# Token routing, local steps: the exchanged halves of queries and keys come by a transfer instead of a second projection

## The chip, the cores and the metric

One core of a Trainium2 chip runs the whole program. The metric is the device time of one execution in microseconds (us). The engines run side by side, each through its own queue in order, and wait for each other on semaphores: TensorE (PE, matmuls; PEld is its weight load), VectorE (DVE), ScalarE (ACT), GpSimd (POOL) and SyncE (SP), which here only issues transfers. PSUM is what matmuls write, SBUF is the memory that all engines share.

## What is computed

Four layers, each a cross attention and a feed-forward part, on x of 2 x 512 tokens with 128 features. The change lies in the second layer's feed-forward part, which is a token-routed attention. Its local half is this (cut):

```python
def local_mha(x, ln_g, ln_b, w_qkv, w_lo):
    ...
    qkv = xn @ w_qkv.T
    q, k, v = jnp.split(qkv, 3, axis=-1)
    q, k, v = (sh(q), sh(k), sh(v))            # 16 heads of 64
    ...
    cos, sin = (jnp.cos(freqs), jnp.sin(freqs))
    q = q * cos + rotate_half(q) * sin
    k = k * cos + rotate_half(k) * sin
    ...
    sim = jnp.einsum('bhnqd,bhnkd->bhnqk', bq, bk) * DIM_HEAD ** (-0.5)
    sim = jnp.where(allow[None, None], sim, NEG)
    attn = jax.nn.softmax(sim, axis=-1)
    out = jnp.einsum('bhnqk,bhnkd->bhnqd', attn, bv)
```

`rotate_half` exchanges the two halves of 32 features of a head, with a sign. Windows are of 64 tokens (W), a window sees itself and the one before. Beside it a router picks tokens by 20 rounds of coordinate descent (`coor_descent`) and a top-k, and a second attention runs over the picked tokens (the routed half).

## The kernel before

Everything in float32. The stage is the function `l1f`, once in each engine's program. Queries and keys are held feature by token: 128 partitions are the 2 x 64 features of a pair of heads, columns are tokens.

**Units and steps.** There are 8 local units (a pair of heads each) of 16 steps (2 batches x 8 windows), then 16 routed units of 7 steps. A step is one window: TensorE makes the scores of 128 rows (`score`, L729), VectorE adds the band and takes the minimum of the negated values (`best`, L1707, with its accumulator read), ScalarE takes the exponential (`soft`, L2179), VectorE the reciprocal of the sums (`recip`, L1725, two steps at a time), GpSimd multiplies (`normalise`, L2424), TensorE turns the tile (`turn`, L1058), ScalarE copies it (`turned`, L2202 and L2205), TensorE multiplies by the values (`value`, L729) and ScalarE copies the result (`valued`, L2222). These run 2 to 10 steps behind each other (`BEST_LAG` and so on). At the end of a unit TensorE folds it into the output by four matmuls of 128x512 (`result`). In steps 4 to 59 VectorE and ScalarE also run the descent (L1647 to L1654 and L2243 to L2245), in steps 59 to 105 VectorE runs the top-k (L1668, L1681).

**Projections.** Queries and keys of unit u are projected during unit u-1, in 8 pieces (`proj`): a piece is the queries or the keys of 256 tokens, by two matmuls of 256 columns, one with the weights `q` (or `k`) and one with the weights in exchanged order `qr` (or `kr`). Both land in one bank of PSUM, and two banks take turns. VectorE multiplies the bank by cosine and sine (`rope`, L1691) into one of two tiles of 128x512 in SBUF (`ropes`); GpSimd adds the two halves of the tile into the unit's queries (two adds of 64x256, L2409, since queries stand block-diagonally in `qbd`; L2410 is the no-op that signals them) or keys (one of 128x256, L2413, `kk`). A score of a new batch waits for the adds.

**What sets the order.** `l1f_schedule` writes one list of half-blocks, two steps to a block, and every engine walks it and takes its own items. `START_AT`, `SECOND_AT` and `PIECES_AT` say at which step of unit 0 or of the unit before a piece is projected (`None`: ahead of step 0), `LOCAL_READ_LAG` how many steps later VectorE reads it (2), `ADD_LAG` when GpSimd adds (3). The waits of `slot_free` keep a bank until its reader is done. SyncE has no work between the expert weights of layer 0 and the last layer.

## Time and profile before

| | |
|---|---|
| median of 3 runs | 773.6 us (771.26 to 775.39) |
| profiled execution | 771.23 us, span of its instructions 769.3 us |
| mean granted clock of TensorE | 0.965 of full speed |
| TensorE busy | 676.9 us, 88% of the span |
| VectorE busy | 416.2 us, 54% |
| ScalarE busy | 388.3 us, 50% |
| GpSimd busy | 328.7 us, 43% |

The shares are means over the whole span with stages of different limits; how much an engine is busy in a stage is read from the table by stretches. A line number is that of the kernel before; L729 is the helper through which nearly all matmuls go, so its groups are told apart by their tiles. A float32 matmul shows as two records. In the timeline a row merges equal instructions (x2, x4), its time runs from the first start to the last end, and the idle time before it stands in brackets with what ended it. Times of one row are of one profiled execution.

### The profile page before, as it was taken

What the parts mean: (1) busy time and instruction counts of PE and PEld (TensorE: products, weight loads), DVE (VectorE), ACT (ScalarE), POOL (GpSimd) and SP (SyncE); (2) the same over time, 40 slices, a digit from 0 to 9 for tenths busy, and PEclk for the clock granted to TensorE, in tenths of its full rate; (3) what the DMA queues carried; (4) which work ended last, traced back from release to release, by engine and by line L of the source; (5) the groups of instructions that cost most, each with busy time, mean ns of one, the idle gap of its engine ahead of it and who ended that gap; (6) DMA issues with size and microseconds to landing.
All of it is one profiled execution on the core that took longest, in us unless ns stands there. A gap on an engine that the chain in (4) does not pass through costs nothing.

```text
span 769.3 us, 13503 instructions
## 1 busy us (share of the span) xinstructions
PE 676.9 (88%) x4397; PEld 494.6 (64%) x4397; DVE 416.2 (54%) x1218; ACT 388.3 (50%) x1206; POOL 328.7 (43%) x519
## 2 busy tenths in 40 slices
PE   6998899988897789999999899999999899868872
PEld 3554344444465577778887689898888654457772
DVE  3663979857625577787887444544434252361112
ACT  3555344445544356776554465555556444524541
POOL 0000234310001288888888256767667200006761
PEclk9999999999999899999999999999999999979997
DMA  9910111100000000000000000000000000026873
GB/s 376 407 56 1 56 55 55 55 1 1 3 1 1 1 0 1 2 2 1 2 1 1 2 1 1 2 2 2 2 1 2 0 1 0 2 99 229 255 250 109
DMA packets 11173, 39.17 MB, mean 51 GB/s; under 512 B 2032, under 2 KB 4088, under 8 KB 10464
## 3 DMA queue, kind: packets, MB, share of 16 engines
q1 hardware_dynamic: 9632, 35.29, 12.5%
q0 software_dynamic: 1472, 3.02, 1.4%
q8 instruction: 36, 0.59, 0.3%
q14 instruction: 33, 0.27, 0.1%
HBM read 34.93 MB, written 3.38 MB: 50 GB/s over the span
## 4 chain that ended last, share of the span: by engine, by line
PE 65%; DVE 12%; POOL 7%; ACT 7%; issue 5%; DMA 3%; SPq 0%; DVEq 0%; POOLq 0%; ACTq 0%
PE ps L729 59%; PE ps L1058 3%; POOL arena L2409 2%; PE ps L841 2%; POOL arena L2424 2%; DMA arena<-token_rows,index 2%; DVE arena L1492 1%; DVE small L1491 1%; ACT ln L2061 1%; ACT ln L2062 1%; POOL ln L2424 1%; POOL arena L2413 1%; ACT arena L2092 1%; ACT arena L2179 1%; ACT arena L2101 1%
## 5 line engine op out<-in xcount | busy, mean ns | idle before, releaser
L729 PE MATMUL ps<-arena 128*128 128x128 f32 (+8 forms) x1028 | 125.0, 321 | 24.0 <-DVE arena L2012 7.9
L729 PEld LDWEIGHTS ps<-arena 128*128 128x128 f32 (+4 forms) x1028 | 98.6, 172 | 49.7 <-issue 12.5
L2424 POOL TENSOR_SCALAR arena<-arena,small 128x128 f32<-128x128 f32 (+1 forms) x160 | 92.3, 588 | 54.6 <-DVE small L1725 52.0
L729 PE MATMUL ps<-arena,w_1f 128*128 128x128 f32 (+3 forms) x416 | 93.4, 359 | 1.5 <-ACT arena L2224 1.0
L2385 POOL TENSOR_TENSOR arena<-arena 128x512 f32<-128x512 f32 x18 | 28.8, 1598 | 131.2 <-DVE arena L1574 131.2
L729 PEld LDWEIGHTS ps<-arena,w_1f 128*128 128x128 f32 (+1 forms) x416 | 65.0, 192 | 19.2 <-issue 14.6
L729 PE MATMUL ps<-y,shared_w 128*128 128x512 f32 x148 | 68.8, 608 | 1.9 <-DVE arena L1546 1.3
L729 PE MATMUL ps<-y,w_1f 128*128 128x256 f32 x256 | 67.0, 388 | 2.1 <-DVE ln L1691 2.1
L2458 POOL DMA_INDIRECT arena<-token_rows,index x23 | 22.4, 973 | 94.2 <-issue 92.4
L1691 DVE TENSOR_TENSOR ln<-ps,const 128x512 f32<-128x512 f32 x64 | 44.0, 687 | 30.9 <-PE ps L729 15.6
L2424 POOL TENSOR_SCALAR ln<-ln,small 128x128 f32<-128x128 f32 (+1 forms) x80 | 46.6, 594 | 22.6 <-DVE small L1725 21.0
L2409 POOL TENSOR_TENSOR arena<-ln 64x256 f32<-64x256 f32 x64 | 47.0, 735 | 15.9 <-DVE ln L1691 13.1
L729 PEld LDWEIGHTS ps<-y,shared_w 128*128 128x128 f32 x148 | 28.3, 194 | 38.2 <-issue 34.9
L729 PEld LDWEIGHTS ps<-y,w_1f 128*128 128x128 f32 x256 | 45.2, 194 | 10.1 <-DVE ln L1691 3.3
L2179 ACT ACTIVATE arena<-w_1x,small 128x128 f32<-128x128 f32 (+1 forms) x86 | 33.2, 389 | 33.5 <-DVE small L1707 33.4
L2345 ACT ACTIVATE arena<-ps,arena 128x128 f32<-128x128 f32 x92 | 26.2, 370 | 41.5 <-PE ps L729 41.5
L2391 POOL MEMSET arena<- 128x2048 f32 x2 | 3.5, 1804 | 85.6 <-DVE y L1439 85.6
L2224 ACT ACTIVATE arena<-ps 128x256 f32<-128x256 f32 x48 | 18.4, 382 | 40.7 <-PE ps L729 40.4
L1491 DVE TENSOR_REDUCE small<-ps 128x8 f32<-128x616 f32 x32 | 25.3, 792 | 21.8 <-PE ps L729 21.8
L2222 ACT ACTIVATE arena<-ps 128x256 f32<-128x256 f32 x64 | 24.0, 375 | 25.8 <-PE ps L729 25.7
L729 PE MATMUL ps<-shared_w,arena 128*128 128x128 f32 (+1 forms) x224 | 35.0, 279 | 2.2 <-ACT ps L2190 2.2
L1058 PE MATMUL ps<-const,arena 128*128 128x128 f32 (+1 forms) x160 | 31.5, 278 | 4.9 <-POOL arena L2424 1.7
(328 smaller groups left out, 1472.2 us busy)
## 6 DMA issues: line engine op xcount, KB each, us to landing
arena<-in_L SPq DMA_DIRECT2D x23, 514.0 KB, 4.9
w_1f<-in_L1f SPq DMA_DIRECT2D x1, 7168.0 KB, 29.6
arena<-expert_weights SPq DMA_DIRECT2D x8, 512.0 KB, 3.6
shared_w<-in_L SPq DMA_DIRECT2D x1, 2884.0 KB, 13.7
const<-in_const SPq DMA_DIRECT2D x1, 1437.0 KB
token_rows<-z SPq DMA_DIRECT2D x5, 256.0 KB, 2.6
null_sel<-in_null_sel SPq DMA_DIRECT2D x1, 1024.0 KB, 31.6
w_h<-in_hash SPq DMA_DIRECT2D x1, 1024.0 KB, 34.8
```

Source lines behind the costliest of these rows:

```text
L729: return nc.tensor.matmul(o, l, r, start=start, stop=stop, skip_group_check=True)
L1058: nc.tensor.transpose(ps[0:m, 6, i % 2 * 128:(i % 2 + 1) * 128], p_t[i % PROBS][:, c0:c0 + m], ident)\
L1491: link(V.tensor_reduce(m[:, g, :], src[:, g], AX.X, ALU.max))
L1691: V.tensor_tensor(ropes[r % 2], slot(PROJ_NO[u, piece]), C("rope")[:, piece % 2 * S:(piece % 2 + 1) * S], ALU.mult)\
L2179: A(o, src, ACT.Exp, bias=negmax[:, i % 8:i % 8 + 1], scale=scale, accum_out=psums[:, i % 8:i % 8 + 1]).then_inc(f1["exp"], 1)
L2222: last = A(dst, src.rearrange("p (w h q) -> p w h q", w=2, q=W), ACT.Identity)
L2224: last = A(mixed[u % 2][:, w * 128:(w + 2) * 128], src, ACT.Identity)
L2345: A(hidden[j % UP_RING][:, f * 128:(f + 1) * 128], ps[:, j % UP_RING, f * 128:(f + 1) * 128], ACT.Gelu_apprx_tanh, bias=staged[j % WEIGHTS ...
L2385: P.tensor_tensor(act_sb[k % 3], lg[j], sg[j], ALU.mult).then_inc(m0["wg"], 1)
L2409: link(P.tensor_tensor(dst, x[0], x[1], ALU.add))
L2424: P.tensor_scalar(p[:, c0:c0 + m], p[:, c0:c0 + m], r, None, ALU.mult).then_inc(f1["nrm"], 1)
L2458: P.indirect_dma_start(fetched[j % ROWS_AHEAD], None, token_rows[:, :], bass.IndirectOffsetOnAxis(ap=index[:, j:j + 1], axis=0))\
```

## The change

A piece becomes the queries or the keys of one batch, 512 tokens, projected once by one matmul of 512 columns; the weights `qr` and `kr` go. ScalarE copies the bank to SBUF (`local`, tile `plain`). SyncE then moves it by four transfers of 32 partitions x 512 into a second tile (`swapped`), each group of 32 partitions to its neighbour's place. VectorE multiplies `swapped` by the sine and `plain` by the cosine, each in place and as a step of its own (`scale`), and GpSimd adds the two tiles in two parts of 256 tokens. There are three such pairs of tiles: two in columns ahead of the weights in `w_1f` (the tile keeps its size), one in the old `ropes`. A piece is read one step after its projection, scaled from the fourth and added from the fifth; from unit 1 on the second part of each stands one and two steps later. ScalarE is now the reader that frees the bank.

```diff
-ROPE_PIECES = LOCAL_PIECES = 8
+ROPE_PIECES = LOCAL_PIECES = 4
 QS = S // 2
+ROPE_RING = 3
+BEFORE_W = 2 * 2 * S
...
-START_AT = [None, None, None, None, 0, 1, 2, 4]
-SECOND_AT = [5, 6, 7, 9, 10, 11, 13, 15]
-PIECES_AT = [1, 3, 5, 7, 9, 11, 13, 15]
+START_AT = [None, None, 0, 1]
+SECOND_AT = [3, 6, 9, 12]
+PIECES_AT = [0, 4, 8, 12]
...
-LOCAL_READ_LAG, ADD_LAG, ROUTED_READ_LAG = 2, 3, 1
+READ_LAG, SCALE_LAG, ADD_LAG = 1, 4, 5
...
+        if local:
+            for part in range(2):
+                later = part if which[0] else 0
+                half_blocks[at + SCALE_LAG + later].append((0, "scale", *which, part))
+                half_blocks[at + ADD_LAG + 2 * later].append((0, "add", *which, part))
...
+            for k in range(ROPE_PIECES * LOCAL_UNITS):
+                sp.wait_ge(*read_out(PROJ_NO[k // ROPE_PIECES, k % ROPE_PIECES]))
+                if k >= 1:
+                    sp.wait_ge(f1["swapped"], 16 * 4 * k)
+                for r in range(4):
+                    sp.dma_start(swapped[k % ROPE_RING][r * 32:(r + 1) * 32, :],
+                                 plain[k % ROPE_RING][(r ^ 1) * 32:(r ^ 1) * 32 + 32, :]).then_inc(f1["swapped"], 16)
...
-                        mm(slot(n)[:, 0:QS], WF(q)[:, f], tokens)
-                        mm(slot(n)[:, QS:S], WF(r)[:, f], tokens).then_inc(f1["proj"], 1)
+                        mm(slot(n), WF("qk"[piece % 2])[:, f], half(y, piece // 2)).then_inc(f1["proj"], 1)
...
-                    V.tensor_tensor(ropes[r % 2], slot(PROJ_NO[u, piece]),
-                                    C("rope")[:, piece % 2 * S:(piece % 2 + 1) * S], ALU.mult)\
-                        .then_inc(f1["projc"], 1)
+                def scale(u, piece, part):
+
+                    k = ROPE_PIECES * u + piece
+                    if part == 0:
+                        dve.wait_ge(f1["swapped"], 16 * 4 * (k + 1))
+                    t = (swapped, plain)[part][k % ROPE_RING]
+                    V.tensor_tensor(t, t, C("rope")[:, (1 - part) * S:(2 - part) * S], ALU.mult).then_inc(f1["scale"], 1)
...
+                def local(u, piece):
+
+                    k = ROPE_PIECES * u + piece
+                    act.wait_ge(f1["proj"], projected_no(u, piece))
+                    if k >= ROPE_RING:
+                        act.wait_ge(f1["rope"], 2 * (k - ROPE_RING + 1))
+                    A(plain[k % ROPE_RING], slot(PROJ_NO[u, piece]), ACT.Identity).then_inc(f1["projca"], 1)
```

On VectorE, ahead of step 0, stand in the kernel before four multiplications (L1691) and then the first reductions (L1707):

```order
L1637 TENSOR_SCALAR arena<-arena 60x448 [waits dve_link]
L1691 TENSOR_TENSOR ln<-ps,const 128x512 [waits f1_proj,f1_cds]
L1691 TENSOR_TENSOR ln<-ps,const 128x512 [waits f1_proj]
L1691 TENSOR_TENSOR ln<-ps,const 128x512 [waits f1_rope,f1_proj] x2
L1707 ISA w_1x,small<-ps,const 128x64 [waits f1_score]
```

In the changed kernel the scalings of two pieces stand there (L1702), which wait for the transfers, and the next two pieces come between the second and third pair of reductions (L1716):

```order
L1648 TENSOR_SCALAR arena<-arena 60x448 [waits dve_link]
L1702 TENSOR_TENSOR w_1f<-w_1f,const 128x512 [waits f1_swapped,f1_cds]
L1702 TENSOR_TENSOR w_1f<-w_1f,const 128x512
L1702 TENSOR_TENSOR w_1f<-w_1f,const 128x512 [waits f1_swapped]
L1702 TENSOR_TENSOR w_1f<-w_1f,const 128x512
L1716 ISA w_1x,small<-ps,const 128x64 [waits f1_score]
```

The source of each has moved from PSUM (`ps`) to SBUF (`w_1f`), and there is one wait to a pair.

Further on, in unit 3, VectorE's rows of the kernel before (descent L1647 to L1654, reciprocal L1725, reductions L1707) hold one multiplication to two steps:

```order
L1691 TENSOR_TENSOR ln<-ps,const 128x512 [waits f1_rope,f1_proj]
L1647 SCALAR_TENSOR_TENSOR small<-small 60x1
L1650 SCALAR_TENSOR_TENSOR small<-small 60x1 [waits f1_cdl,dve_link]
L1653 TENSOR_TENSOR small<-small 60x1 [waits dve_link]
L1654 TENSOR_SCALAR arena<-arena,small 60x448 [waits dve_link]
L1725 RECIPROCAL small<-small 128x2 [waits f1_nrm,f1_exp]
L1707 ISA w_1x,small<-ps,const 128x128 [waits f1_exp,f1_score]
```

The changed kernel has two scalings in a row there, and none in the next two steps:

```order
L1702 TENSOR_TENSOR w_1f<-w_1f,const 128x512 [waits f1_swapped]
L1702 TENSOR_TENSOR w_1f<-w_1f,const 128x512
L1658 SCALAR_TENSOR_TENSOR small<-small 60x1
L1661 SCALAR_TENSOR_TENSOR small<-small 60x1 [waits f1_cdl,dve_link]
L1664 TENSOR_TENSOR small<-small 60x1 [waits dve_link]
L1665 TENSOR_SCALAR arena<-arena,small 60x448 [waits dve_link]
L1734 RECIPROCAL small<-small 128x2 [waits f1_nrm,f1_exp]
```

GpSimd's adds keep their number and sizes, and move from one wait to each piece of 256 tokens to one wait to each of 512.

On SyncE, after the eight rows of layer 0, the kernel before goes on to the last layer (`token_rows`):

```order
L691 DMA arena<-expert_weights 128x1024
L691 DMA arena<-expert_weights 128x1024 [waits m0_hw] x6
L701 DMA token_rows<-z 128x512 [waits r3_act]
L701 DMA token_rows<-z 128x512
L704 DMA token_rows<-z 128x512
```

The changed kernel has 32 groups of four transfers between the two, each group behind ScalarE's copy and the group before:

```order
L698 DMA arena<-expert_weights 128x1024
L698 DMA arena<-expert_weights 128x1024 [waits m0_hw] x6
L707 DMA w_1f<-w_1f 32x512 [waits f1_projca]
L707 DMA w_1f<-w_1f 32x512 x3
L707 DMA w_1f<-w_1f 32x512 [waits f1_swapped,f1_projca]
L707 DMA w_1f<-w_1f 32x512 x3
```

Nothing else was in SyncE's way in this stretch before.

## Rows read from the trace of the kernel before

**Rows 1.** The page's part 1: busy us, share of the span and instructions.

```profile
PE 676.9 (88%) x4397; PEld 494.6 (64%) x4397; DVE 416.2 (54%) x1218; ACT 388.3 (50%) x1206; POOL 328.7 (43%) x519
```

**Rows 2.** Busy time by stretches: start:end, length, engines, granted clock, DMA share, GB/s.

```profile
core 0: us, PE busy (x) PEld busy (x) DVE busy (x) ACT busy (x) POOL busy (x), PEclk, DMA share, GB/s
264.60:288.00 23.40, 20.68 (x110) 17.52 (x110) 15.14 (x63) 11.70 (x50) 17.51 (x27) 0.93 0.00 1
300.00:322.30 22.30, 20.65 (x122) 16.76 (x121) 16.67 (x73) 15.15 (x67) 18.43 (x30) 1.00 0.01 1
...
364.60:384.90 20.30, 20.30 (x122) 16.89 (x123) 16.63 (x67) 11.70 (x50) 17.63 (x29) 1.00 0.01 2
```

**Rows 3.** The chain that ended last, in order of time: start, us, what.

```profile
300.58 1.18 POOL arena L2424 x2
...
369.93 1.76 PE ps L729 x12
```

**Rows 4.** Groups by line, 258:450: busy us, mean ns, idle before.

```profile
L729 PE MATMUL ps<-y,w_1f 128*128 128x256 f32 x256 | 67.0, 388 | 2.1 <-DVE ln L1691 2.1
...
L1691 DVE TENSOR_TENSOR ln<-ps,const 128x512 f32<-128x512 f32 x64 | 44.0, 687 | 30.9 <-PE ps L729 15.6 <-POOLq L2410 14.6
```

**Rows 5.** Timeline of VectorE and GpSimd in layer 0's feed-forward part.

```profile
85.82 0.75 DVE L1562 SCALAR_TENSOR_TENSOR arena<-ps,bias,arena 128x512 f32<-128x512 f32 x1
...
107.07 0.68 DVE L1590 TENSOR_TENSOR arena<-arena 128x512 f32<-128x512 f32 x1
...
85.99 1.27 POOL L2385 TENSOR_TENSOR arena<-arena 128x512 f32<-128x512 f32 x1 [85.55 <-DVE arena L1574]
...
107.23 1.65 POOL L2385 TENSOR_TENSOR arena<-arena 128x512 f32<-128x512 f32 x1 [2.64 <-DVE arena L1574]
```

**Rows 6.** Timeline of VectorE and GpSimd in the first routed unit.

```profile
455.25 1.02 DVE L1831 TENSOR_TENSOR w_1f<-const,arena 128x384 f32<-128x384 f32 x2
...
455.30 1.47 POOL L2431 TENSOR_SCALAR ln<-const,arena,small 128x32 f32<-128x32 f32 x2
...
457.76 0.70 POOL L2431 TENSOR_SCALAR ln<-const,arena,small 128x32 f32<-128x32 f32 x2
```

**Rows 7.** Timeline of VectorE and GpSimd beside the memset.

```profile
296.34 1.54 DVE L1654 TENSOR_SCALAR arena<-arena,small 60x448 f32<-60x448 f32 x1
...
296.05 1.59 POOL L2439 MEMSET shared_w<- 128x1792 f32 x1
```

**Rows 8.** A wait in 300:322.3 (us, times, longest), and GpSimd's timeline.

```profile
POOL arena L2424 <- DVE small L1725: 2.1, 2, 1.5
...
396.45 1.18 POOL L2424 TENSOR_SCALAR arena<-arena,small 128x128 f32<-128x128 f32 x2 [0.17 <-POOL arena L2409]
```

**Rows 9.** A ScalarE group, transfer issues with us to landing, SyncE's timeline.

```profile
L2279 ACT ACTIVATE shared_w<-ps 128x512 f32<-128x512 f32 x2 | 1.1, 610 | 0.0
...
token_rows<-z SPq DMA_DIRECT2D x5, 256.0 KB, 2.6
ln<-place_rows SPq DMA_DIRECT2D x4, 256.0 KB, 3.3
...
758.57 1.76 SPq L716 DMA_DIRECT2D ln<-place_rows x4
```

**Rows 10.** Timeline of the stage's start: TensorE, then GpSimd and VectorE.

```profile
257.62 3.88 PE L729 MATMUL ps<-y,w_1f 128*128 128x256 f32 x16
264.59 0.68 PE L729 MATMUL ps<-arena 128*128 128x64 f32 x4 [3.09 <-POOL arena L2413]
265.11 3.26 PE L729 MATMUL ps<-y,w_1f 128*128 128x256 f32 x8
...
270.27 1.89 PE L729 MATMUL ps<-y,w_1f 128*128 128x256 f32 x8
...
262.93 1.52 POOL L2413 TENSOR_TENSOR arena<-ln 128x256 f32<-128x256 f32 x2
...
291.21 0.20 DVE L1707 CUSTOM_DVE_ANT_0 w_1x<-ps,const 128x64 f32<-128x64 f32 x1
```

More of the change, by code:

```diff
@@ L218, in l1f_schedule, with piece @@
     before = []
-    def piece(at, kind, which, lag):
+    def piece(at, kind, which, local=False):
         if at is None:
             before.extend([(kind, *which), ("read", *which)])
-            if lag == LOCAL_READ_LAG:
-                before.append(("add", *which))
+            before.extend((x, *which, part) for x in ("scale", "add") for part in range(2))
             return
         half_blocks[at].append((1, kind, *which))
-        half_blocks[at + lag].append((0, "read", *which))
-        if lag == LOCAL_READ_LAG:
-            half_blocks[at + ADD_LAG].append((0, "add", *which))
+        half_blocks[at + READ_LAG].append((0, "read", *which))
+        if local:
[3 more added lines that the diff above has]
+                half_blocks[at + ADD_LAG + 2 * later].append((0, "add", *which, part))
     for u in range(LOCAL_UNITS):
@@ L234, in l1f_schedule @@
         for p, at in enumerate([START_AT, SECOND_AT][u] if u < 2 else PIECES_AT):
-            piece(None if at is None else first + at, "proj", (u, p), LOCAL_READ_LAG)
+            piece(None if at is None else first + at, "proj", (u, p), True)
     last = UNIT_FIRST[LOCAL_UNITS - 1]
@@ L241, in l1f_schedule @@
             at = UNIT_FIRST[u - 1] + (FIRST_ROUTED_AT if u == LOCAL_UNITS else ROUTED_PIECES_AT)[p]
-            piece(at, "proj", (u, p), ROUTED_READ_LAG)
+            piece(at, "proj", (u, p))
     hot = 0
@@ L314, in reader @@
         return {"gather": "scalar", "cib": "scalar", "flip": "vector", "nulls": "vector", "resflip": "vector"}[piece]
-    return "vector" if u < LOCAL_UNITS or piece == 1 else "scalar"
+    return "vector" if u >= LOCAL_UNITS and piece == 1 else "scalar"
 READ_OUT = [(reader(*x), sum(reader(*p) == reader(*x) for p in PIECES[:i + 1])) for i, x in enumerate(PIECES)]
@@ L551, in build @@
         m3 = {k: sem(f"m3_{k}") for k in ("tp", "tc", "up", "gelu", "dn", "ev")}
-        f1 = {k: sem(f"f1_{k}") for k in ("rs", "xq", "xk", "cds", "proj", "projc", "rope", "score", "max", "exp", "rec",
+        f1 = {k: sem(f"f1_{k}") for k in ("rs", "xq", "xk", "cds", "proj", "projc", "scale", "swapped", "rope", "score", "max", "exp", "rec",
                                           "nrm", "turn", "ptc", "pv", "mixc", "cdm", "cdl", "zero", "acc", "lo",
@@ L1003, in proj @@
                             pe.wait_ge(s_y, 2 * LN_LOCAL + 2)
-                        q, r = ("q", "qr") if piece // 2 % 2 == 0 else ("k", "kr")
-                        t0 = piece // 4 * S + piece % 2 * QS
-                        tokens = y[:, t0:t0 + QS]
-                        mm(slot(n)[:, 0:QS], WF(q)[:, f], tokens)
-                        mm(slot(n)[:, QS:S], WF(r)[:, f], tokens).then_inc(f1["proj"], 1)
+                        mm(slot(n), WF("qk"[piece % 2])[:, f], half(y, piece // 2)).then_inc(f1["proj"], 1)
                         return
@@ L1834, in l1f @@
                 for item in SCHEDULE:
-                    if item[0] == "read" and isinstance(item[2], int) and item[1] < LOCAL_UNITS:
-                        rope(item[1], item[2])
+                    if item[0] == "scale":
+                        scale(*item[1:])
                     elif item[0] == "best":
@@ L2285, in l1f @@
                         gathered(item[1])
+                    elif item[0] == "read" and isinstance(item[2], int) and item[1] < LOCAL_UNITS:
+                        local(item[1], item[2])
                     elif item[0] == "read" and reader(item[1], item[2]) == "scalar":
@@ L2514, in _layout @@
     qkv = i["L1_ffn_w_qkv"]
-    other = np.arange(IN1).reshape(H, 2, DH1 // 2)[:, ::-1].reshape(-1)
     def beside(a, b):
```

69 lines of the change are left out of this document (34 added, 35 removed).

## The prediction

> **What bounds the kernel now.** I read the page's shares first, then the busy time by stretches of the local stage, then the chain of waits there, and last the single instructions of VectorE and GpSimd. The page [rows 1] shows TensorE busy for 88% of the span and says nothing on where that matters. The change touches only the local part of the token-routing stage, about 259 to 417 us, so only this part is read. A unit (a pair of heads) is 16 steps, and the table by stretches [rows 2] is cut where the four 128x512 matmuls start that end a unit, so a full stretch is the time of one unit. Two regimes show. In 364.6:384.9 TensorE is busy 20.30 of 20.30 us: it paces these units, and GpSimd has 2.7 us of slack. In the unit from 300.0 to 322.3 (the next is like it) TensorE idles 1.6 of 22.3 us, and the chain of waits [rows 3] runs through GpSimd's normalisations (L2424) and adds in one piece after another, while in the later part it is pieces of TensorE, 12 records each. GpSimd is busy 18.4 us in the first and 17.6 us in the second [rows 2]. So TensorE stands above GpSimd by only some 2 us: what the change takes from TensorE is worth at most that, and what it adds to GpSimd or VectorE comes on top.
>
> **TensorE: the projections.** A piece today is two matmuls over 256 tokens, one with the weights and one with the weights of the exchanged halves; 64 pieces, 256 records, 67.0 us busy [rows 4]. Two pieces in a row, 8 records, take 1.89 us [rows 10], the tail of the last record among it, so a piece is about 0.9 us. The changed kernel has 32 pieces of one 512-column matmul each, as many columns to a piece and half the pieces: 4 x 0.9 = 3.6 us less per unit. The unit of 20.3 us would be 16.7 us of TensorE. If nothing else moved, GpSimd would then be the bound, with 17.6 us busy [rows 2] and four waits of 0.17 us a unit behind its own 64-row adds [rows 8]: 18.2 us.
>
> **VectorE: what it reads.** Today L1691 reads PSUM and the constant, 64 times 687 ns [rows 4]. The changed kernel multiplies two tiles in SBUF in place, also 64 times 128x512, and such an instruction (L1590) takes 0.68 us alone [rows 5]. So VectorE's own time stays: 5.5 us per unit before and after. But what it holds up does not stay. GpSimd's 128x512 product L2385 takes 1.27 us when VectorE beside it runs L1562 (one input in PSUM), and 1.65 us where L1590, with both inputs in SBUF, began 0.16 us ahead of it [rows 5]: 0.38 us lost to one instruction. The second case is nearer still: two L1831 of 384 columns, both inputs in SBUF, back to back, and the two GpSimd instructions that start beside them take 1.47 us where the same two take 0.70 us a little later [rows 6]. That is 0.77 us for 768 columns. It also goes the other way: L1654, 448 columns, takes 1.54 us and ends with GpSimd's memset, which began 0.3 us ahead of it [rows 7]. L1691, which reads PSUM, stands beside GpSimd's adds all the time, and two of them still take 1.52 us [rows 10]. I conclude that the edit turns 64 instructions that pass GpSimd freely into 64 that exclude it. In the order after, the two of a piece stand together nearly always, as the L1831 do, so a piece costs GpSimd 0.77 x 1024/768 = 1.03 us and a unit 4 x 1.03 = 4.1 us. From below the bound is 8 x 0.38 = 3.0 us if each falls singly, less what falls in GpSimd's idle time, which may be most of it (0.5 us); from above it is the whole duration each, 8 x 0.69 = 5.5 us. I take 4.1, by the row with two in succession.
>
> The Trainium skill, SBUF — State Buffer, section "Who interferes with whom", says that a VectorE instruction with two SBUF inputs contends with a GpSimd one that reads SBUF, and that the later one waits until the first has finished. The direction agrees with rows 5 and 6. By its wording each would cost the full instruction, 5.5 us a unit, and the sum below would end 8 us higher; the rows show less, and I go by the rows.
>
> **GpSimd paces the later units.** Own work 18.2 us, 4.1 us of exclusion, and some 0.8 us of waits for reciprocals that remain when it is the bound: 23.1 us against 20.3, so +2.8 us. In the units up to step 59, where the descent also runs on VectorE, GpSimd is busy 18.4 of 22.3 us, and of its idle time 2.1 us is waiting for L1725 in the unit from 300.0 [rows 8]. There the exclusion adds 4.1 us and I let 1.0 us of it fall in that idle time, since VectorE no longer waits for the ring of two tiles (14.6 us over the stage, [rows 4]): +3.1 us. Units 1 to 6 are affected; the last has no pieces of a next one. Steps 16 to 59 are 2.75 units, 2.75 x 3.1 = 8.5 us; steps 60 to 111 are 3.25 units, 3.25 x 2.8 = 9.1 us.
>
> **ScalarE and the transfer.** ScalarE gets 32 evictions of 128x512 at 0.61 us [rows 9], 2.4 us a unit on top of 11.7 to 15.2 us [rows 2]: hidden under GpSimd's 23 us. SyncE gets 128 transfers of 64 KB. The trace has none of that size; the nearest are transfers of 256 KB, 2.6 to 3.3 us from issue to landing, and four issues take 1.76 us [rows 9]. One exchange is four issues, so the last one starts 1.3 us after the first and lands 2.6 to 3.3 us later, or sooner for a quarter of the bytes; I take 3.9 us with the 2.6 us row. Exchanges run one at a time, since SyncE waits for the one before. At 4 steps a piece, 5.7 us at the new pace, 3.9 us fit. The way from the step's eviction to the first scaling is 3 steps, about 4.3 us, so VectorE finds the exchange done, or waits some tenths of a us; it reaches this point ahead of GpSimd and that is not added.
>
> **The start is exposed.** Today the first projection starts at 257.62 and the first score at 264.59, behind the add that starts at 262.93 [rows 10]. After: first projection done at 258.6, eviction 0.6, exchange 3.9, the second exchange 3.9 behind it, two scalings 1.3, two adds 1.4: score at 269.7, 5.1 us later. After that eight exchanges in a row feed units 0 and 1. The first two land by 267.0; the third can start only after the first scores have gone (its projection is behind them on TensorE) at about 272, and six times 3.9 us from there end at 295.4. The first reduction of unit 1 stands at 291.21 [rows 10]; it comes about 0.6 us and a scaling behind that, 296.5. So the whole lead-in costs 5.3 us, and what GpSimd loses in unit 0 lies beside it. TensorE's clock: behind the 3.09 us idle ahead of 264.59, eight records of the projection take 3.26 us, where eight take 1.89 a little later [rows 10], and the granted clock of the stretch is 0.93 [rows 2]: part of it ran at 1.2 GHz instead of 2.4. That idle stretch grows to 11 us, and at 1.2 GHz the scores and projections of unit 0 take twice their time; they lie beside the exchanges, so I book nothing.
>
> **Sum.** 5.3 + 8.5 + 9.1 = 22.9 us. The profiled execution took 771.2 us (span 769.3 and 1.9 around it), which gives 794.1; the median of the runs, 773.6, lies 2.4 us above the profiled one, so the forecast of the median is 796.5, rounded 796.
>
> **Rivals.** (a) *GpSimd isn't held up*, because the scalings fall in gaps or exclusion needs more than these rows show. Then TensorE's relief counts: GpSimd's 18.2 + 1 = 19.2 us against 20.3 later, and 20.6 against 22.3 earlier, is -1.1 x 3.25 - 1.7 x 2.75 = -8.3 us, with the lead-in -3.0: 770.6. If the lead-in is caught up too, 765.3. This is the side where the kernel gets faster; it decides below 0.5 us of exclusion a unit. For it: GpSimd idles 2.7 us in a later unit, and what falls there costs nothing. Against: rows 5 and 6, and that this idle time goes once TensorE is no longer the bound. (b) *The exclusion is half absorbed*: 1.5 to 2 us a unit. Later units come to 18.2 + 1.8 + 0.8 = 20.8 (+0.5), earlier ones +0.8, with the lead-in +9.1 us: 782.7; with more absorbed, 778. (c) *The exchange paces*: if four 64 KB transfers between 32 partitions need 6.5 us or more, a unit is at least 26 us: +5.7 x 3.25 + 3.8 x 2.75 + 5.3 + 8 x 2.6 for the longer start is 55 us, 829. Against: 256 KB land in 2.6 us. (d) *The two causes add*: VectorE, blocked behind GpSimd at each scaling, is late with reciprocals, and GpSimd waits for them beside its own loss: 1.5 us more a unit, +9 us, 805.
>
> **Chances.** Forecast with its own bounds, 785 to 803: 0.54. (d), 803 to 812: 0.16. (b), up to 785: 0.13, of which 0.05 below 777.5. (a): 0.12, of which 0.08 below 769.7 and 0.04 above. (c): 0.05. About 0.5% of the time, 3.9 us, is what a measurement of this kernel can tell from no change, so "same" is 769.7 to 777.5: 0.05 + 0.04 = 0.09. Faster is 0.08, slower 0.54 + 0.16 + 0.08 + 0.05 = 0.83. The range 777 to 812 leaves out (c), (a) and a little of (b): it holds 0.8.
>
> **What the profile after would show.** TensorE's projection records: 64 instead of 256, about 35 us, and TensorE idle some 5 us in every local unit. The marks of the units 23 us apart instead of 20.3, and 25 in the first ones. GpSimd's adds and normalisations longer in the mean (L2424 above 0.6 us, adds above 0.72) with the loss beside VectorE's scalings; these above 0.69 us in the mean. The first score at about 269.7 us. If GpSimd's means stay as they are, the step on exclusion is wrong; if VectorE idles long ahead of the scalings for a transfer, (c) is right.

## The result and the profile after

| | before | after |
|---|---|---|
| median of the runs | 774.25 us (771.26 to 775.39) | 805.32 us (802.63 to 807.35) |
| ratio | | 1.0418, 95% interval 1.0385 to 1.0452 |
| profiled execution, its span | 771.2, 769.3 us | 802.6, 800.8 us |

The change makes the kernel 31 us slower. Medians and ratios here and below are of undisturbed runs alone; two of the four runs of clock_kept, 819.3 us (the profiled one) and 818.4 us, were in a slower state and are left out of them. Page, part 1, of the kernel after; it answers to [rows 1]:

```profile
PE 667.1 (83%) x4205; PEld 464.4 (58%) x4205; DVE 421.3 (53%) x1218; ACT 405.2 (51%) x1238; POOL 345.2 (43%) x519
```

TensorE has 10 us less to do, GpSimd 16.5 us more, with the same 519 instructions. Busy time by stretches, columns as in [rows 2]: first projection to first score, from there to the four 128x512 products that end unit 0, and then one unit to a row, cut at the same products:

```profile
260.20:273.30 13.10, 1.93 (x7) 0.65 (x5) 4.04 (x6) 2.39 (x5) 4.73 (x6) 0.67 0.17 41
273.30:318.90 45.60, 31.25 (x126) 21.27 (x127) 26.07 (x103) 25.95 (x101) 32.65 (x44) 0.72 0.19 47
318.90:342.80 23.90, 18.26 (x99) 12.23 (x98) 17.10 (x73) 18.07 (x72) 19.70 (x28) 1.00 0.19 46
...
392.80:415.80 23.00, 18.38 (x99) 12.22 (x98) 17.42 (x68) 14.07 (x54) 19.41 (x29) 1.00 0.19 47
```

Where the 31.5 us of span lie. From the first projection to the end of unit 0: 58.7 us against 42.4, **+16.3 us**. The next six units: 144.0 against 129.4 us, **+14.6 us** (23.9, 26.6, 23.4, 23.0, 22.6 and 24.5 against 22.3, 22.1, 20.4, 20.1, 20.6 and 23.9). The first projection itself starts 2.6 us later, and what follows is 2.0 us shorter; both lie outside the change, as runs of one kernel differ by some us.

A later unit takes 23 us, yet neither TensorE (18.4 busy) nor GpSimd (19.4) is full; in [rows 2] TensorE was, with 20.30 of 20.30. The chain of waits in this unit (start, us, what), which answers to [rows 3]:

```profile
399.67 0.61 ACT ln L2170
400.84 0.59 SPq L707
401.48 0.59 SPq L707
402.11 1.98 DMA ln<-ln
404.11 0.75 DVE ln L1702
...
410.98 0.73 POOL arena L2428
411.78 0.73 POOL arena L2428
412.67 1.19 POOL ln L2445 x2
```

It goes through the new steps: ScalarE's copy, SyncE's issues, a transfer of 64 KB, a scaling, then (left out, 404.9 to 411.0) VectorE's own queue of top-k and reductions up to a later scaling, two adds, a normalisation. What VectorE and GpSimd wait for in this unit (us, times, longest):

```profile
DVE ln L1702 <- DMA ln<-ln: 1.8, 1, 1.8
DVE w_1f L1702 <- DMA w_1f<-w_1f: 1.1, 1, 1.1
POOL arena L2428 <- DVE w_1f L1702: 1.5, 2, 0.9
POOL arena L2434 <- DVE ln L1702: 0.9, 1, 0.9
```

VectorE waits 2.9 us for transfers, and GpSimd, which idles 3.6 us, waits 2.4 us of it for scalings and not at all for reciprocals. Unit 2, the longest with 26.6 us, shows what such a wait can do: VectorE's scaling, then ScalarE's exponential, then two stretches of that unit:

```profile
360.54 1.29 DVE L1702 TENSOR_TENSOR w_1f<-w_1f,const 128x512 f32<-128x512 f32 x2 [1.93 <-DMA w_1f<-w_1f]
...
363.98 0.40 ACT L2196 ACTIVATE ln<-w_1x,small 128x128 f32<-128x128 f32 x1 [2.08 <-DVE small L1716]
...
362.00:366.00 4.00, 1.51 (x10) 1.19 (x10) 2.37 (x11) 1.99 (x10) 3.42 (x6) 1.00 0.28 68
366.00:369.40 3.40, 3.02 (x9) 1.58 (x10) 3.20 (x15) 2.24 (x10) 2.67 (x3) 0.65 0.00 0
```

VectorE's reductions (L1716) stand behind the wait for the transfer, the exponentials behind the reductions, TensorE runs dry (1.51 of 4.00 us), and behind that its granted clock is 0.65.

Groups by line, 258:470 (busy us, mean ns, idle before), which answer to [rows 4], [rows 6] and [rows 8]:

```profile
L744 PE MATMUL ps<-y,w_1f 128*128 128x512 f32 x64 | 36.7, 665 | 0.0
...
L1702 DVE TENSOR_TENSOR w_1f<-w_1f,const 128x512 f32<-128x512 f32 x44 | 33.1, 775 | 24.1 <-DMA w_1f<-w_1f 23.8
...
L2445 POOL TENSOR_SCALAR arena<-arena,small 128x128 f32<-128x128 f32 x70 | 49.8, 720 | 8.0 <-DVE small L1734 5.2 <-POOL arena L2428 2.6
```

The scalings went from 687 to 775 ns (44 of them; the 20 in the old `ropes` took 738), and GpSimd's normalisation of 128x128 from 616 (the same group of the kernel before, 258:450, shown below) to 720 ns. VectorE idles 23.8 us ahead of these 44 scalings for a transfer, and 7.9 us ahead of the other 20. That sum is no loss by itself: in the kernel before it idled 30.9 us ahead of the same 64 instructions, for TensorE and GpSimd [rows 4].

```profile
L2424 POOL TENSOR_SCALAR arena<-arena,small 128x128 f32<-128x128 f32 x75 | 45.5, 616 | 15.4 <-DVE small L1725 13.0 <-POOL arena L2409 2.0 <-PE ps L729 0.3
```

The start of the stage, which answers to [rows 10]; SyncE's issues, VectorE's scalings, GpSimd's adds, TensorE's first and ninth score:

```profile
262.02 6.40 SPq L707 DMA_DIRECT2D w_1f<-w_1f  x8
276.83 2.41 SPq L707 DMA_DIRECT2D ln<-ln  x4
...
266.02 1.29 DVE L1702 TENSOR_TENSOR w_1f<-w_1f,const 128x512 f32<-128x512 f32 x2 [4.87 <-DMA w_1f<-w_1f]
269.82 1.82 DVE L1702 TENSOR_TENSOR w_1f<-w_1f,const 128x512 f32<-128x512 f32 x2 [2.50 <-DMA w_1f<-w_1f]
...
267.47 3.63 POOL L2428 TENSOR_TENSOR arena<-w_1f 64x256 f32<-64x256 f32 x4 [15.34 <-DVE w_1f L1702]
271.73 1.40 POOL L2434 TENSOR_TENSOR arena<-w_1f 128x256 f32<-128x256 f32 x2 [0.63 <-DVE w_1f L1702]
...
273.27 1.19 PE L744 MATMUL ps<-arena 128*128 128x64 f32 x4 [11.17 <-POOL arena L2434]
...
289.72 0.69 PE L744 MATMUL ps<-arena 128*128 128x64 f32 x2 [8.31 <-POOL arena L2434]
```

Issues of 0.60 us each, 2.4 to an exchange, and 4.0 us from the first issue to the last landing. The first score comes 13.1 us behind the first projection (before: 7.0); the ninth, with which the second batch begins, waits again, 8.3 us.

### The profile page after: what moved, and what is told of

Same layout as the page of the kernel before. It is cut to its first block, busy times and chain, and to the rows that moved or that the text cites. A ratio compares the mean times of both kernels' runs of the same rounds, so it can differ in the third digit from the quotient of the medians.

```text
span 800.8 us, 13253 instructions
## 1 busy us (share of the span) xinstructions
PE 667.1 (83%) x4205; PEld 464.4 (58%) x4205; DVE 421.3 (53%) x1218; ACT 405.2 (51%) x1238; POOL 345.2 (43%) x519
## 3 DMA queue, kind: packets, MB, share of 16 engines
q1 hardware_dynamic: 15776, 42.64, 16.5%
## 4 chain that ended last, share of the span: by engine, by line
PE 58%; DVE 13%; ACT 8%; DMA 7%; POOL 5%; issue 5%; SPq 3%; DVEq 0%; ACTq 0%; POOLq 0%
PE ps L744 52%; DMA arena<-token_rows,index 3%; PE ps L1069 3%; SPq L707 2%; PE ps L856 2%; DMA w_1f<-w_1f 2%; DVE arena L1503 1%; DVE small L1502 1%; ACT ln L2070 1%; ACT ln L2071 1%; POOL arena L2445 1%; DVE w_1f L1702 1%; POOL arena L2479 1%; POOL arena L2428 1%; POOL place_rows L2485 1%
## 5 line engine op out<-in xcount | busy, mean ns | idle before, releaser
L744 PE MATMUL ps<-arena 128*128 128x128 f32 (+8 forms) x1028 | 127.8, 325 | 38.0 <-POOL arena L2434 19.5
L744 PEld LDWEIGHTS ps<-arena 128*128 128x128 f32 (+4 forms) x1028 | 96.9, 175 | 66.9 <-issue 26.4
L2445 POOL TENSOR_SCALAR arena<-arena,small 128x128 f32<-128x128 f32 (+1 forms) x160 | 101.0, 642 | 51.7 <-DVE small L1734 48.8
L2445 POOL TENSOR_SCALAR ln<-ln,small 128x128 f32<-128x128 f32 (+1 forms) x80 | 52.6, 667 | 18.8 <-DVE small L1734 17.4
L1069 PE MATMUL ps<-const,arena 128*128 128x128 f32 (+1 forms) x160 | 33.5, 288 | 22.7 <-ACT arena L2219 13.9
L1702 DVE TENSOR_TENSOR w_1f<-w_1f,const 128x512 f32<-128x512 f32 x44 | 33.1, 775 | 24.1 <-DMA w_1f<-w_1f 23.8
L2428 POOL TENSOR_TENSOR arena<-w_1f 64x256 f32<-64x256 f32 x44 | 33.6, 764 | 26.7 <-DVE w_1f L1702 24.8
L1716 DVE CUSTOM_DVE_ANT_0 w_1x<-ps,const 128x128 f32<-128x128 f32 (+1 forms) x128 | 30.3, 272 | 12.2 <-PE ps L744 12.0
L744 PE MATMUL ps<-y,w_1f 128*128 128x512 f32 x64 | 36.7, 665 | 0.0
L2239 ACT ACTIVATE arena<-ps 128x256 f32<-128x256 f32 x64 | 24.1, 376 | 23.4 <-PE ps L744 23.4
```

Of the source, the lines that this page charges most:

```text
L744: return nc.tensor.matmul(o, l, r, start=start, stop=stop, skip_group_check=True)
L1069: nc.tensor.transpose(ps[0:m, 6, i % 2 * 128:(i % 2 + 1) * 128], p_t[i % PROBS][:, c0:c0 + m], ident)\
L1702: V.tensor_tensor(t, t, C("rope")[:, (1 - part) * S:(2 - part) * S], ALU.mult).then_inc(f1["scale"], 1)
L1716: V.tensor_tensor_reduce(s_t[i % 4][:, 0:nk], scores(i)[:, 0:nk], C("band")[:, 128 - nk:128], -DH1 ** -0.5, 3e38, ALU.add, ALU.min, m).the ...
L2239: last = A(dst, src.rearrange("p (w h q) -> p w h q", w=2, q=W), ACT.Identity)
L2428: last = P.tensor_tensor(dst, x[0][r].rearrange("p (w q) -> p w q", q=W), x[1][r].rearrange("p (w q) -> p w q", q=W), ALU.add)
```

## The experiments

All times are medians, ratios are to the kernel before on the same chip. "To unit 0's end" counts from the first projection: 42.4 us before, 58.7 us after.

**1. Exclusion alone, in the kernel before**

```diff
-                    V.tensor_tensor(ropes[r % 2], slot(PROJ_NO[u, piece]),
+                    V.tensor_tensor(ropes[r % 2], half(y, 0),
```

> The kernel before, with one operand replaced: its 64 multiplications read a tile in SBUF (the normalised tokens) where they read the PSUM bank, so that both inputs lie in SBUF. Projections and their waits stay; the queries and keys are then not the reference's. This is the exclusion alone, without transfers, copies or another start. If exclusion of GpSimd is what lengthens the units (theory): 8 single instructions a unit at 0.38 us or more each, 3.0 us; in the units up to step 59 some 1 us of it falls in idle time, +2.0 x 2.75, and in the later ones GpSimd comes to 17.6 + 3.0 + 0.8 = 21.4 against TensorE's 20.3, +1.1 x 3.25: +9 us, 783; with 0.69 us each, +16 us, 790. GpSimd's normalisations above 0.594 us in the mean. If exclusion is not the cause (rival: the serial chain of copy, transfer and scaling lengthens the units): 774 to 776, and GpSimd's means as they were.

Measured: 793.4 us (787.6 to 794.4), ratio 1.023 (1.017 to 1.029). Page part 1 of before_sbuf:

```profile
PE 688.6 (87%) x4397; PEld 499.9 (63%) x4397; DVE 422.9 (53%) x1218; ACT 389.4 (49%) x1206; POOL 352.8 (45%) x519
```

Its multiplications and GpSimd's normalisations, by line (258:470):

```profile
L1691 DVE TENSOR_TENSOR ln<-y,const 128x512 f32<-128x512 f32 x64 | 50.7, 792 | 46.3 <-POOLq L2410 25.4 <-PE ps L729 15.1 <-POOL arena L2413 5.3
...
L2424 POOL TENSOR_SCALAR arena<-arena,small 128x128 f32<-128x128 f32 (+1 forms) x84 | 60.6, 733 | 23.2 <-DVE small L1725 20.6 <-POOL arena L2409 2.5
```

A later unit of it, by stretches:

```profile
384.50:407.10 22.60, 21.27 (x122) 16.88 (x121) 17.73 (x66) 11.93 (x50) 20.16 (x29) 1.00 0.00 1
```

One operand moved from PSUM to SBUF, no other edit, costs 18 us by the ratio and 20 us by the medians, more than the 783 or 790 us that I had expected. TensorE, which reads the same tile, takes 1.03 us for a piece as before. GpSimd is busy 352.8 - 328.7 = 24.1 us more: 0.38 us for each of the 64 instructions, the 0.38 us of [rows 5]; VectorE's own rise from 687 to 792 ns. Unit 0's end comes 50.7 us behind the first projection (+8.3), later units are 22.5 to 23.1 us apart. The exclusion shows by itself, and it also costs in unit 0, where the prediction had booked nothing. The 50.7 us hold a lower clock too: 0.88 from the first score to unit 0's end, against 0.95 before.

**2 and 3. Exchanges that overlap, and all of unit 0 in front**

```diff
-                if k >= 1:
-                    sp.wait_ge(f1["swapped"], 16 * 4 * k)
...
-                                 plain[k % ROPE_RING][(r ^ 1) * 32:(r ^ 1) * 32 + 32, :]).then_inc(f1["swapped"], 16)
+                                 plain[k % ROPE_RING][(r ^ 1) * 32:(r ^ 1) * 32 + 32, :]).then_inc(swap_done[k % ROPE_RING][0], 16)
```

```diff
-START_AT = [None, None, 0, 1]
+START_AT = [None, None, None, None]
+ADDS_AT = {(0, 2): 2, (0, 3): 3}
```

> The changed kernel, but each of the three pairs of tiles has its own semaphore, so that SyncE no longer waits for the landing of the exchange before: exchanges overlap, and are then paced by the issues, 4 x 0.6 = 2.4 us, in place of 4.0 us. If the longer lead-in comes from exchanges in a row (theory): of the second batch's and unit 1's exchanges each comes up to 1.6 us sooner, 4 to 8 us of the 16 us over what the lead-in took before: 797 to 801. Units later than that as they are, 22.6 to 23.4 us apart. If the order of the work (the projections of pieces 2 and 3 stand behind the first scores) sets it (rival): 804 to 806.

> As the one with a semaphore for each pair of tiles, and besides all four projections and copies of unit 0 stand ahead of step 0 (scalings and adds of the second batch at steps 2 and 3). If exchanges that start late are what the lead-in waits for (theory): the third and fourth exchange follow the second at 2.4 us each and land by about 274, so the ninth score, at 289.7 in the changed kernel, comes some 8 us sooner; the end 8 to 12 us sooner: 793 to 797. If the lead-in is limited by TensorE at 1.2 GHz or by GpSimd in unit 0 instead (rival): 2 us or less better than the kernel with only the semaphores.

Measured: 809.4 us, ratio 1.046 (1.039 to 1.052), and 806.8 us, ratio 1.042 (1.035 to 1.048). Neither gains; the theory that exchanges in a row set the total of the lead-in falls, in both. ring_sems, scalings and adds at the start:

```profile
263.60 1.29 DVE L1702 TENSOR_TENSOR w_1f<-w_1f,const 128x512 f32<-128x512 f32 x2 [4.86 <-DMA w_1f<-w_1f]
266.07 2.16 DVE L1702 TENSOR_TENSOR w_1f<-w_1f,const 128x512 f32<-128x512 f32 x2 [1.18 <-DMA w_1f<-w_1f]
...
265.04 3.77 POOL L2428 TENSOR_TENSOR arena<-w_1f 64x256 f32<-64x256 f32 x4 [15.34 <-DVE w_1f L1702]
268.96 1.40 POOL L2434 TENSOR_TENSOR arena<-w_1f 128x256 f32<-128x256 f32 x2
```

The second exchange does land 1.3 us sooner behind the first (2.47 us between the scalings' starts, 3.80 before). But then the second pair of scalings falls wholly beside GpSimd's adds, takes 2.16 us where 1.29 is its own time, and the adds take 3.77: the first score comes 12.7 us behind the first projection in place of 13.1. In lead_ring the ninth score comes 24.1 us behind it in place of 29.5, and unit 0's end only 2.4 us sooner (56.3 us). What is won at the ninth score is mostly given back within the unit, and the six units behind it take 149.5 us (150.6 in ring_sems) where the changed kernel has 144.0.

**4. The products first, the exchange behind them**

VectorE multiplies the bank itself, so that it reads PSUM; the sine product is exchanged; GpSimd, not VectorE, waits for the transfer.

```diff
+                    V.tensor_tensor(sines[k % 2], slot(n), C("rope")[:, S:2 * S], ALU.mult).then_inc(f1["scale"], 1)
...
+                    V.tensor_tensor(plain[k % ROPE_RING], slot(n), C("rope")[:, 0:S], ALU.mult)\
+                        .then_inc(f1["projc"], 1)
...
-                    A(plain[k % ROPE_RING], slot(PROJ_NO[u, piece]), ACT.Identity).then_inc(f1["projca"], 1)
...
-    sin = np.concatenate([-np.sin(angle), np.sin(angle)] * 2)
+    sin = np.concatenate([np.sin(angle), -np.sin(angle)] * 2)
```

> The changed kernel turned round: VectorE multiplies the PSUM bank itself, once by the sine (rows exchanged in the constant) and once by the cosine, the sine product is exchanged by the four transfers, and GpSimd adds. Same result, same instructions on VectorE and GpSimd as in the changed kernel, but VectorE reads PSUM; no copy on ScalarE; a semaphore for each pair of tiles, and all of unit 0 ahead of step 0. If exclusion lengthens the units (theory): GpSimd's durations go back to 0.59 and 0.72 us in the mean, units 20.6 us apart in the early part and 19.2 later (GpSimd's 18.2 + 1), 8 us less than before over six units; lead-in 4 to 8 us longer than before: 768 to 774. If the transfer's chain and not exclusion is what costs (rival): units stay 23 us apart, 790 to 797.

Measured: 773.6 us, ratio 1.000 (0.996 to 1.003). All 31 us are gone, with the same 128 transfers. First score to unit 0's end, and a later unit, of products_first:

```profile
273.20:308.70 35.50, 26.27 (x122) 18.51 (x123) 26.30 (x100) 21.19 (x92) 28.72 (x44) 0.85 0.22 53
...
394.50:415.20 20.70, 17.86 (x99) 12.11 (x99) 16.85 (x63) 11.68 (x50) 17.33 (x28) 1.00 0.22 52
```

GpSimd's busy time is back at 328.1 us, the later units at 20.65 us. But I had expected 19.2 us for the later ones: TensorE's work went from 20.3 to 17.8 us a unit, GpSimd's is 17.3, and the unit takes what it took before. This kernel alters several things at once (source, place of the wait, no copy on ScalarE, a semaphore for each pair of tiles, order at the start), so it shows that the loss is avoidable and not how it splits.

**5 to 7. TensorE's clock, TensorE's relief**

```diff
+                    if i in (0, 8):
+                        if i == 8:
+                            pe.wait_ge(f1["max"], i - 2)
+                        idle_products(4, 20 if i == 0 else 10)
```

(clock_kept; products_first_clock has 12 at i = 0 and none at 8), and projected_twice:

```diff
+                        mm(slot(n), WF("qk"[piece % 2])[:, f], half(y, piece // 2))
                         mm(slot(n), WF("qk"[piece % 2])[:, f], half(y, piece // 2)).then_inc(f1["proj"], 1)
```

> The changed kernel with TensorE given products that nobody reads: 20 of 256 columns ahead of the first score, in the 11.2 us gap, and 10 ahead of the ninth, in the 8.3 us gap; nothing else is altered. In the changed kernel the granted clock is 0.72 from the first score to the end of unit 0 (before: 0.95) and TensorE busy 31.3 of 45.6 us there. If the clock at 1.2 GHz makes a part of the longer lead-in (theory now, against the prediction, which booked nothing): the clock of unit 0 above 0.85, the mark of unit 0's end, 58.7 us behind the first projection, 4 to 8 us sooner, 798 to 801. If unit 0 is paced by GpSimd and the exchanges whatever the clock (rival): 804 to 807 with a higher clock.

> The kernel in which VectorE's products come first, with 12 products that nobody reads ahead of the first score, where TensorE waits for GpSimd. There the granted clock was 0.86 in the start and 0.85 in unit 0. If the clock costs something in unit 0 of this kernel too: 1 to 3 us less than products_first, 770 to 773, and unit 0's end nearer than 46.3 us to the first projection. If unit 0 is GpSimd's alone (28.7 of 35.5 us busy): no difference, 773 to 774.

> The changed kernel with each of the 32 projections of the local units issued twice in a row into the same bank: 3.7 us more for TensorE in a unit, which gives back all that the change took from it. If GpSimd's work and the step's latency pace the units (theory): within 3 us of the changed kernel, 803 to 808, the units 22.6 to 23.5 us apart. If TensorE's relief is worth something there (rival): up to 3.7 x 6 = 22 us more, 815 to 827.

Measured: clock_kept 806.6 us (two runs, 804.3 and 808.9), ratio 1.043 (1.038 to 1.049); products_first_clock 777.5 us, ratio 1.004 (1.000 to 1.008). No gain in either. products_first_clock by stretches, first projection to first score, from there to unit 0's end:

```profile
263.00:275.10 12.10, 9.30 (x34) 5.72 (x32) 6.05 (x10) 1.27 (x3) 4.32 (x7) 1.00 0.30 71
275.10:310.50 35.40, 27.22 (x123) 18.75 (x124) 25.68 (x100) 21.18 (x92) 28.73 (x44) 0.81 0.21 51
```

The granted clock is 1.00 in the gap, as meant, and then 0.81 in the unit, where products_first has 0.85: the stretches at 1.2 GHz moved, they did not go. The profile of clock_kept (819.3 us) has the same course: 1.00, then 0.74 and 0.81. Besides, the first score came 12.1 us behind the first projection in place of 10.8, for a reason that stays open. So these runs don't tell what the clock costs in unit 0; they tell that 12 or 20 idle products don't buy it back.

projected_twice: 819.2 us, ratio 1.057 (1.053 to 1.062), 14 us over the changed kernel: within the rival's 815 to 827, so the theory that GpSimd and the step's latency alone pace the units falls. Its units are 25.1 to 25.9 us apart where the changed kernel's are 22.6 to 23.4:

```profile
406.40:431.60 25.20, 21.73 (x107) 13.67 (x106) 18.00 (x67) 13.94 (x54) 17.85 (x29) 1.00 0.17 43
```

TensorE idles 4.6 us in a unit of the changed kernel, and still two thirds of 3.7 us of added work come out at the end. Its work stands in the chain with the other engines' work; only a third of it is hidden.

**8. A longer lag**

```diff
-BEST_LAG, SUM_LAG, TURN_LAG, TURNED_LAG, VALUE_LAG, MIX_LAG, OUT_LAG = 2, 4, 6, 8, 8, 10, 10
+BEST_LAG, SUM_LAG, TURN_LAG, TURNED_LAG, VALUE_LAG, MIX_LAG, OUT_LAG = 2, 4, 6, 8, 10, 12, 12
```

> The kernel in which VectorE's products come first, with the value products of a step, their eviction and the unit's end two steps later than now, so that TensorE no longer waits for ScalarE's copy of the transposed probabilities. In the later units of products_first TensorE is busy 17.8 of 20.65 us and GpSimd 17.4: neither is full. If the latency of the chain through the engines sets the 20.65 us (theory): units under 20 us apart, 767 to 771. If GpSimd's bursts of adds set it (rival): units as far apart as they were, 773 to 776 with the longer way out at the end.

Measured: 783.3 us, ratio 1.015 (1.011 to 1.018). The later units take 20.65 us as before. In the profiled execution, the shortest of five with 777.9 us, unit 0 takes 1.1 us and the six units 3.2 us more; where the rest of the 10 us lies isn't shown. TensorE's wait for ScalarE's copy is not what sets them.

**9 and 10. Transfer away, scaling away**

In no_transfer SyncE's loop goes and the first scaling reads `plain`; in no_scaling an empty instruction passes the signal on, which takes some 5.5 us of VectorE's own work out of a unit together with the exclusion.

```diff
-                    V.tensor_tensor(t, t, C("rope")[:, (1 - part) * S:(2 - part) * S], ALU.mult).then_inc(f1["scale"], 1)
+                    V.tensor_tensor(t, plain[k % ROPE_RING], C("rope")[:, (1 - part) * S:(2 - part) * S], ALU.mult).then_inc(f1["scale"], 1)
```

```diff
-                    V.tensor_tensor(t, t, C("rope")[:, (1 - part) * S:(2 - part) * S], ALU.mult).then_inc(f1["scale"], 1)
+                    dve.engine_nop().then_inc(f1["scale"], 1)
```

> The changed kernel without its 128 transfers: the sine product takes ScalarE's copy as it is in place of the exchanged one, so queries and keys are not the reference's. Copy, both scalings from SBUF, adds and their steps stay. So the exclusion is all there and the exchange is gone. If exclusion and exchange each have their own share (theory): units 22.6 to 24 us apart as before_sbuf and the changed kernel both have them, and unit 0's end 50 to 53 us behind the first projection, where the changed kernel has 58.7 and before_sbuf 50.7: 792 to 798. If the lengthening of the units comes from the exchange after all (rival): units 20.5 us apart, 780.

> The changed kernel without its 64 scalings (VectorE only waits for the transfer and passes the signal on), so sine and cosine are left out of queries and keys. Copy, transfers and adds stay: the exclusion is gone, and 5.5 us of VectorE a unit with it, the exchange is all there. If exclusion lengthens the units (theory): GpSimd's normalisations at 0.59 and adds at 0.72 us, units 20.7 us apart or less, unit 0's end 47 to 51 us behind the first projection, 773 to 780. If the exchange or the new steps of the adds do it (rival): units 22.5 us apart, 790 or more.

Measured: no_transfer 801.8 us, ratio 1.037 (1.032 to 1.042); no_scaling 792.2 us, ratio 1.026 (1.021 to 1.030). Without any transfer the kernel is only some 4 us faster (I had expected 7 to 13); without the scalings it is 13 us faster, and still 18 us slower than before. A unit of no_transfer, one of no_scaling, and what VectorE waits for at the start of no_scaling (262:318; us, times, longest):

```profile
337.10:360.40 23.30, 17.79 (x98) 12.04 (x97) 15.24 (x63) 16.75 (x70) 19.84 (x28) 1.00 0.00 1
```

```profile
383.30:404.60 21.30, 18.09 (x98) 12.06 (x97) 11.60 (x56) 14.07 (x54) 17.49 (x29) 1.00 0.21 51
```

```profile
DVE small L1733 <- DMA w_1f<-w_1f: 10.4, 3, 6.3
```

My expectation for no_scaling, 773 to 780 us, was wrong by 12 us. GpSimd's time is back (328.8 us on its page), so the exclusion is really gone. Of what remains, the waits show one part: the transfer is waited for in VectorE's queue, the reciprocals (L1733) stand behind it, and GpSimd and TensorE stand behind the reciprocals. The times from the first projection on, side by side:

| | to first score | from there to unit 0's end | six units |
|---|---|---|---|
| before | 7.0 | 35.4 | 129.4 |
| before_sbuf (exclusion only) | 8.4 | 42.3 | 141.0 |
| no_scaling (exchange, copy, new order) | 11.6 | 41.4 | 134.4 |
| no_transfer (exclusion, copy, new order) | 8.8 | 46.0 | 146.8 |
| after | 13.1 | 45.6 | 144.0 |
| products_first | 10.8 | 35.5 | 127.6 |

Each figure is from one profiled execution, and no_transfer's six units ran at a granted clock of 0.89 to 1.00. The exclusion alone adds 1.4, 6.9 and 11.6 us to the three columns. What the change does besides it (no_scaling, relieved of VectorE's scalings, so rather too little) adds 4.6, 6.0 and 5.0 us. The two don't add up: together they would be 35 us, the changed kernel has 31. And the transfer's part of the second is small where the exclusion is there too (no_transfer).

**11 and 12. The unit's last products apart from one another**

In the place of one row of four 128x512 products per local unit (3.6 us on TensorE), four items, here and in the kernel before:

```diff
+            if u < LOCAL_UNITS and at in (7, 9, 15):
+                out.append(("part", u, at // 15, int(at == 9)))
+            if 0 < u < LOCAL_UNITS and at == 1:
+                out.append(("part", u - 1, 1, 1))
```

> The kernel in which VectorE's products come first, and besides the four 128x512 products that end a local unit no longer stand in a row: each is issued by itself, the first batch's at the unit's steps 7 and 9, the second's at 15 and at the next unit's step 1. In products_first TensorE is busy 17.8, GpSimd 17.4 of 20.65 us, and every unit has a row of 3.6 us on TensorE in which the other engines run dry. If that row is what keeps the units at 20.65 us (theory): 1 to 2 us less a unit, units 18.7 to 19.7 us apart, 763 to 769, below both kernels. If GpSimd's bursts of adds keep them there (rival): 772 to 775.

> The kernel before, with the four 128x512 products that end a local unit spread over its steps in the same way. There TensorE is busy 20.3 of 20.3 us in the later units, so spreading can give nothing in those; in the units up to step 59 it idles 1.6 of 22.3 us. Theory: within 3 us of the kernel before, 770 to 774; only with TensorE's work cut does spreading pay. Rival (the row in the unit's end is what costs in both): 5 to 8 us less, 765 to 768.

Measured: products_first_split 764.6 us (760.6 to 769.5), ratio 0.989 (0.985 to 0.994); before_split 769.6 us, ratio 0.994 (0.992 to 0.996). A later unit of either, the first of products_first_split:

```profile
369.90:388.80 18.90, 17.24 (x99) 11.97 (x98) 16.80 (x66) 11.53 (x50) 17.84 (x30) 1.00 0.23 55
```

```profile
371.30:391.30 20.00, 20.00 (x123) 16.69 (x122) 16.82 (x67) 11.93 (x50) 17.93 (x29) 1.00 0.01 2
```

Now the saved projections pay: 18.9 us a unit, where before_split stays at 20.0 with TensorE full. products_first_split beats both kernels of the case, by 1.1% and by 5%. Against before_split its lead is 5 us in the medians, though single runs overlap (760.6 to 769.5 against 765.4 to 772.5) and so do the intervals (0.985 to 0.994 against 0.992 to 0.996). Spreading alone gave the kernel before 0.6%: little in the later units, where TensorE is full, and 1 to 2 us in the first ones, where it was not (units 1 and 2 are 20.3 and 21.0 us long against 22.3 and 22.1).

## Why the prediction was right where it was, and where it was not

The forecast was 796 us, the kernel takes 805.3: slower, as said, and within the range, but 9 us above the forecast. That it lies within is in part luck: the lead-in was 11 us too small and the six units 3 us too large.

- **The exclusion** was the right mechanism, shown by run 1, with GpSimd's busy time back in runs 4 and 10. Its size a unit, 4.1 us by the row with two instructions in succession [rows 6], was too high: GpSimd's busy time rose 16.5 us over 64 scalings, 0.26 us each, 2.1 us a unit; alone in the kernel before it was the 0.38 us of [rows 5], 3.0 us a unit. The other side, that VectorE's scalings grow too, was named as a sign but put at nothing in the sum: it is 0.05 to 0.09 us each after and 0.10 in run 1. L1590's 0.68 us, which the prediction calls "alone", stands beside GpSimd's L2385 in [rows 5]; but scalings that met nothing took 0.68 us as well.
- **The units.** Forecast +17.6 us over six units, measured +14.6. The sum came near for another reason than the one given. "GpSimd paces the later units" asked for 23 us of GpSimd, and it is busy 19.4 of 23.0: 1.8 us over the 17.6 of [rows 2] where 4.1 were forecast, and 3.6 us idle where 1.5 were. Of the idle time 2.4 us is for scalings, which wait for transfers, and none for reciprocals, for which 0.8 us was booked. The unit is a chain through ScalarE, SyncE, the transfer, VectorE and GpSimd, and TensorE's work counts in it too (run 7).
- **TensorE's relief.** The 64 records of the projections take 36.7 us (about 35 forecast), and TensorE idles 4.6 us in a later unit (some 5). Its busy time fell by 1.9 to 2.5 us a unit, not by 3.6. The prediction's bound without exclusion, 18.2 us of GpSimd and 19.2 with its waits, did not come: in products_first, where GpSimd isn't held up, the unit stayed at 20.65 us. Run 11 came to 18.9, so the bound was hidden by the four products in a row.
- **The lead-in** is the term that was mis-sized: 5.3 us booked, 16.3 measured. Its first part was near: the first score 6.1 us later from the first projection, 5.1 forecast, with 4.0 us for an exchange (3.9 forecast). What failed is the step that what GpSimd loses in unit 0 lies beside the exchanges. Behind the first score unit 0 takes 45.6 us against 35.4. The exclusion alone takes 6.9 us of this (run 1), the rest of the change without exclusion 6.0 (run 10).
- **The wait for the transfer in VectorE's queue**, booked as "some tenths of a us" and not added, was more. Of the 31.7 us of idle time ahead of scalings 7.4 lie ahead of the first score, where they were booked as exchanges; 9.3 lie in the rest of unit 0 and 15.0 in the six units, 2.5 us a unit. VectorE doesn't reach this point ahead of GpSimd to no effect, since reductions, the scalings themselves and, in unit 0, reciprocals (GpSimd waits 6.4 us for them there) stand behind it.
- **TensorE's clock**, foreseen and booked at nothing: 0.72 in unit 0 against 0.95 (0.88 in run 1, 0.76 in no_scaling, 0.80 in no_transfer). Its price stays open. Runs 5 and 6 could not lift it over the unit, so they don't measure it.
- **The rivals.** (d), 803 to 812 us, holds the measured time, but its mechanism, VectorE late with reciprocals by 1.5 us in every unit, is not what the units show: in units 1 to 5 GpSimd waits 1.5 us in all for reciprocals, where it waited 13.0 us before. Something like it is at work in unit 0. (c) is out: an exchange takes 4.0 us and no_transfer gains only 4 us, though the exchange stands in the chain; the sign named for it, VectorE idle long ahead of the scalings, came and did not mean it. (a) is out by run 1. (b) had GpSimd's loss a unit nearly right (1.5 to 2 us against 2.1), and its total, 782.7, falls 23 us short through what else the change costs.

The Trainium skill, SBUF — State Buffer, section "Who interferes with whom", would by its wording have given 5.5 us a unit. In the mean, runs 1 and after show 3.0 and 2.1 us lost by GpSimd. Single meetings do cost the full length, as here in unit 2, where two scalings take 1.28 us, what they take alone, and one normalisation takes 1.90 us in place of some 0.60:

```profile
354.64 1.28 DVE L1702 TENSOR_TENSOR w_1f<-w_1f,const 128x512 f32<-128x512 f32 x2
...
354.41 1.90 POOL L2445 TENSOR_SCALAR arena<-arena,small 128x128 f32<-128x128 f32 x1 [0.42 <-DVE small L1734]
```

That the mean is lower fits with scalings that meet nothing in GpSimd's idle time. But by the trace's times it is the instruction that began 0.23 us earlier that lost here, so the skill's rule that the later of the two waits is not borne out by this row, and the row decides.

How the exclusion, the wait in VectorE's queue, the new order of the pieces and the clock share the 10 us of unit 0 behind the first score stays open: with the exclusion alone it is 7 us, without it 6, and these overlap. ScalarE's copy and the new order by themselves were not tried.

## What to carry to other kernels

Before an operand is moved from PSUM to SBUF on VectorE, look whether GpSimd works beside it: here that one edit cost 18 to 20 us with not one instruction more. Put the wait for a transfer on the engine, and at the step, where nothing that others need stands behind it; multiplying before the exchange, with that wait moved to GpSimd and the start put in another order, gave all 31 us back. And when an engine's work is cut and the unit's time stays, look for a row of its instructions in which the others run dry: spreading it took 1.7 us off a later unit of the kernel with the cut, and at most 0.6 us off one of the kernel without.
